# The reset gate's product with the low part of the state, moved behind the first two input products

**Trace summary.** The page is one execution under the profiler, slowest core; times in us unless marked ns, Lnnn a source line. Parts: engine busy times, 40 slices in busy tenths (PEclk is TensorE's granted clock), DMA queues, the critical chain, the costliest instruction groups (busy, mean ns, idle before and its releaser), DMA issues.

```text
span 1514.3 us, 30138 instructions
## 1 busy us (share of the span) xinstructions
PE 1450.0 (96%) x10506; PEld 1159.4 (77%) x10506; DVE 1235.8 (82%) x2930; ACT 1142.6 (75%) x2142; POOL 647.4 (43%) x873
## 2 busy tenths in 40 slices
PE   4789999999999999999999999999999999999995
PEld 2567888878887878877778778878878888788774
DVE  4688888888888888888888888888888888888753
ACT  2587888788778778778778777878877887887652
POOL 1134435444434545434554434444444344544442
PEclk8799999999999999999999999999999999999997
DMA  3000001100000010000000100000010001000000
GB/s 97 21 22 22 22 15 29 29 22 22 28 29 14 21 35 21 21 14 28 27 21 21 35 21 14 28 28 21 21 35 22 15 29 29 22 8 15 9 7 14
DMA packets 57095, 36.07 MB, mean 24 GB/s; under 512 B 2368, under 2 KB 52672, under 8 KB 57024
## 3 DMA queue, kind: packets, MB, share of 16 engines
q1 hardware_dynamic: 55728, 33.76, 7.6%
q10 hardware_dynamic: 1296, 1.38, 0.3%
HBM read 26.68 MB, written 8.45 MB: 23 GB/s over the span
## 4 chain that ended last, share of the span: by engine, by line
PE 88%; DVE 7%; ACT 2%; issue 2%; POOL 0%; DMA 0%; DVEq 0%; ACTq 0%; POOLq 0%
PE P L362 9%; PE P L485 9%; PE P L490 8%; PE P L491 7%; PE P L439 6%; PE P L451 4%; PE P L505 3%; PE P L502 3%; PE P L521 2%; PE P L520 2%; PE P L522 2%; PE P L519 2%; PE P L512 2%; PE P L498 2%; PE P L503 2%; PE P L381 2%
## 5 line engine op out<-in xcount | busy, mean ns | idle before, releaser
L916 POOL TENSOR_TENSOR ZH<-ZG,HT 128x512 f32<-128x512 f32 x160 | 205.5, 1285 | 488.9 <-ACT ZG L764 488.8
L911 POOL TENSOR_TENSOR HTL<-HT,HTH 128x512 fp32r<-128x512 f32 x160 | 205.3, 1287 | 222.6 <-DVE HTH L1150 191.6
L490 PE MATMUL P<-HTH,WHHH 128*128 128x512 f32 x480 | 219.2, 457 | 0.2
L491 PE MATMUL P<-HTH,WHHL 128*128 128x512 f32 x480 | 190.0, 396 | 0.0
L1098 DVE TENSOR_TENSOR SC<-P,ADJT 128x1024 f32<-128x1024 f32 x128 | 156.1, 1219 | 27.2 <-PE P L439 26.8
L764 ACT ACTIVATE ZG<-P,BRZ 128x512 f32<-128x512 f32 x160 | 109.7, 686 | 70.4 <-PE P L522 68.5
L745 ACT ACTIVATE SC<-SC 128x1024 f32<-128x1024 f32 x128 | 136.1, 1063 | 32.0 <-DVE SC L1098 30.7
L706 ACT ACTIVATE HA<-XA,SHIFT,RSTD 128x128 f32<-128x128 f32 x256 | 110.4, 488 | 50.7 <-POOL SHIFT L905 50.7
L759 ACT ACTIVATE R<-P,BRZ 128x512 f32<-128x512 f32 x160 | 109.1, 695 | 50.0 <-PE P L505 48.9
L1131 DVE SCALAR_TENSOR_TENSOR P<-P,SMALL,R 128x512 f32<-128x512 f32 x160 | 119.2, 754 | 33.0 <-ACT R L759 31.7
L485 PEld LDWEIGHTS P<-A,H 128*128 128x128 f32 x1024 | 129.0, 192 | 21.0 <-ACT H L775 12.6
(11 more groups left out here) (122 smaller groups left out, 3808.4 us busy)
## 6 DMA issues: line engine op xcount, KB each, us to landing
XIN<-in_x SPq DMA_DIRECT2D x32, 256.0 KB, 3.1
ADJ<-in_adj SPq DMA_DIRECT2D x32, 256.0 KB, 3.0
CAP<-cap_dram SPq DMA_DIRECT2D x32, 256.0 KB, 3.3
out<-OUT SPq DMA_DIRECT2D x32, 256.0 KB, 2.5
ZH<-in_w2t ACTq DMA_DIRECT2D x1, 256.0 KB, 5.8
B1R<-in_b1r ACTq DMA_DIRECT2D x1, 256.0 KB, 6.5
SQUARE<-in_square ACTq DMA_DIRECT2D x1, 192.0 KB, 4.1
R<-in_wiht ACTq DMA_DIRECT2D x1, 192.0 KB, 4.8
```

What stands on the lines that cost most here:

```text
L490: pe.matmul(bank[:, :, :], WHHH[:, c, :], S.HTH[:, :, :], start=True, stop=False)
L491: pe.matmul(bank[:, :, :], WHHL[:, c, :], S.HTH[:, :, :], start=False, stop=False)
L911: pool.tensor_tensor(S.HTL[:, :, :], S.HT[:, :, :], S.HTH[:, :, :].bitcast(F32), ALU.subtract).then_inc(S.s_htl, 1)
L916: pool.tensor_tensor(S.ZH[:, :, :], S.ZG[:, :, :], S.HT[:, :, :], ALU.mult)\
```

**Old kernel.**

- median of 3 runs: 1517.36 us (1516.36 to 1519.41)
- profiled execution: 1516.5 us, span 1514.3 us
- TensorE matmul busy: 1450.0 us, 96%
- VectorE busy: 1235.8 us, 82%
- ScalarE busy: 1142.6 us, 75%
- GpSimd busy: 647.4 us, 43%

**Computes.**

```python
def _gru_cell(m, h, w_ih, w_hh, b_ih, b_hh):
    gi = m @ w_ih.T + b_ih
    gh = h @ w_hh.T + b_hh
    i_r, i_z, i_n = jnp.split(gi, 3, axis=-1)
    h_r, h_z, h_n = jnp.split(gh, 3, axis=-1)
    r = jax.nn.sigmoid(i_r + h_r)
    z = jax.nn.sigmoid(i_z + h_z)
    n = jnp.tanh(i_n + r * h_n)
    return (1.0 - z) * n + z * h
...
for l in range(weight.shape[0]):
    m = jnp.einsum('bnd,de->bne', h, weight[l])
    agg = jnp.einsum('bij,bid->bjd', A, m)
    h = _gru_cell(agg, h, w_ih, w_hh, b_ih, b_hh)
```

**Patch.** The product of the low part of the state with the reset gate's weights leaves the end of `reset_hidden` and goes into `reset_input`, behind the two products with AGH and ahead of the one with AGL. Its wait for the low part goes with it. All operands, shapes and counts stay.

```diff
 
                 pe.wait_ge(S.s_hth, LAYERS * i + l + 1)
                 hidden_high(gated(S, l), 0, S)
-                pe.wait_ge(S.s_htl, LAYERS * i + l + 1)
-                pe.matmul(gated(S, l)[:, :, :], WHHH[:, 0, :], S.HTL[:, :, :], start=False, stop=False)
 
             def reset_input(S, i, l):
                 pe.wait_ge(S.s_agh, LAYERS * i + l + 1)
                 pe.matmul(gated(S, l)[:, :, :], VH[:, l, 0, :], S.AGH[:, :, :], start=False, stop=False)
                 pe.matmul(gated(S, l)[:, :, :], VL[:, l, 0, :], S.AGH[:, :, :], start=False, stop=False)
+
+                pe.wait_ge(S.s_htl, LAYERS * i + l + 1)
+                pe.matmul(gated(S, l)[:, :, :], WHHH[:, 0, :], S.HTL[:, :, :], start=False, stop=False)
                 pe.wait_ge(S.s_agl, LAYERS * i + l + 1)
```

**Outcome.** Run time stayed within half a per cent, down by 0.12%.

The kernel after takes 1516.61 us (median; 1514.87 to 1519.25), that before, beside it, 1518.41 us (1516.36 to 1520.16): ratio 0.9988, 95% interval 0.9983 to 0.9994, so 1.8 us less.

The account below looks back on a forecast made before the run. The prediction took TensorE to bound the kernel, so only waits could change. Its sum, 0.4 + 3.2 - 0.6, gave 3.0 us less: 1514.4 us, with a range of 1508 to 1519 us.

Parts of the forecast that it names:

- TensorE bounds the kernel, and a moved product costs the same where it goes: TensorE's chain is 88% matmuls in one fixed order; 160 moved products keep slots of 0.23 us, so only waits can change.
- Where the aggregate stands ahead of both halves of its gate, the last product's wait for AGL stays: In the same step, work between aggregate and last product is the same in either order, so the wait stays.
- Where an aggregate stands between the halves of another slot's gate (slot first, step 0), 0.2 us a round go, 3.2 us in all: Slot second, step 3: aggregate starts 0.23 us sooner, its last product waits about 0.2 us less; 3.2 us over sixteen rounds.
- about 0.2 us of the wait go: Slot second, step 3: of the last product's 0.34 us wait for AGL, about 0.2 us vanish each round.
- Waits for AGH grow and are swallowed: Waits for AGH, 1.5 us in 4, may grow by up to a slot each, mostly swallowed ahead of AGL.
- The 0.6 us that the sum took off for them: Loss of 0.6 us in the forecast sum, set against the gains where waits for AGH may grow.
- The way to the other side: Input products wait for AGH about 0.23 us in two places of each round, adding 7.4 us: 1525 us; slower given 0.13.
- The 0.4 us of the one wait for the state's low part: At the moved product's old place, its single wait for GpSimd's low part goes: a sure gain of 0.4 us.

**Why the prediction was right in its total and wrong in its place.**

**The main cause.** The change moves ten products of a round, one for each of five recurrent steps in each of two slots, `first` and `second`, and the gain comes from one of them. Slot first's product of step 4 used to run ahead of the attention products of slot second; moved behind them, it lets them start 0.24 us sooner against TensorE's other work. The norm that hangs on them, over VectorE, GpSimd and ScalarE, comes sooner by as much, and with it ScalarE's copy of the state, which stands behind that norm in ScalarE's list. The aggregate of slot second, step 2 (the product of the state with the adjacency), finds this copy ready and takes 0.81 us from its start to the next product, in place of 0.91 us. With that one product moved the kernel took 1516.80 us against 1518.16 us, with the other nine moved 1518.70 us; with no product moved and the copy put ahead of the norm, 1516.61 us.

In what follows AGH is the high part of an aggregate, a copy by ScalarE, and AGL the low part, VectorE's subtraction behind it; the last product of a reset gate needs AGL. The halves of a gate are its products with the state and, behind them, its products with the aggregate.

**TensorE bounds the kernel, and a moved product costs the same where it goes: right.** Each takes 0.23 us in either place, and with the nine products moved that have no effect on that copy a round was 89.46 us against 89.44 us before.

**Where the aggregate stands ahead of both halves of its gate, the last product's wait for AGL stays: right.** Two waits of a round are of this kind: 0.51 us before and 0.48 us after (slot first, step 2), and 0.23 us in both (slot second, step 0).

**Where an aggregate stands between the halves of another slot's gate (slot first, step 0), 0.2 us a round go, 3.2 us in all: wrong.** This term was nearly the whole sum. With that product alone moved, a round was 89.48 us, no shorter than the 89.44 us before. Its first half holds: the aggregate of slot second, step 3, does start sooner, 0.69 us in place of 0.93 us behind the product with the state's high part. The step that failed is the next one, "about 0.2 us of the wait go": that an aggregate done sooner brings its AGL sooner. With that product alone moved the last product waited 0.34 us for AGL, as before, and in the kernel with all ten moved the stretch from the product with the high part to the one behind the last product takes 4.56 us, as before. ScalarE's timeline shows what sets AGH, and through it AGL. Before, from its copy of slot second's state to the AGH of the aggregate in question:

```profile
778.82 0.59 ACT L775 COPY H<-P 128x512 f32<-128x512 f32 x1 [0.52 <-PE P L362]
...
781.71 0.59 ACT L755 CAST AGH<-P 128x512 fp32r<-128x512 f32 x1
```

After, with all that lies between:

```profile
779.64 0.59 ACT L776 COPY H<-P 128x512 f32<-128x512 f32 x1 [0.52 <-PE P L362]
780.12 0.88 ACT L707 ACTIVATE HA<-XIN,SHIFT,RSTD 128x128 f32<-128x128 f32 x2
780.90 0.57 ACT L756 CAST AGH<-P 128x512 fp32r<-128x512 f32 x1
781.36 1.27 ACT L741 ACTIVATE YTH<-P,SMALL 128x512 fp32r<-128x512 f32 x2
782.51 0.59 ACT L756 CAST AGH<-P 128x512 fp32r<-128x512 f32 x1
```

ScalarE is busy without a gap from the copy of the state (779.64) to the second AGH, that of the aggregate in question (782.51), 2.87 us; before, it was 2.89 us. The copy that opens this run waits for a transposition on TensorE (L362) that stands ahead of the moved product in either kernel, so the move does not touch it: AGH starts 2.85 us behind the product with the high part before (781.71 - 778.86) and 2.84 us after (782.51 - 779.67). AGH was late because ScalarE had other work first, and TensorE's head start turned into waits. The Trainium skill, "TensorE: Matmul & The Clock Gate", section "Architectural detail: the array is 16× 32×32, not 1× 128×128", says that ScalarE and VectorE take their work strictly in order; these rows agree.

**Waits for AGH grow and are swallowed: right.** They grew from 1.5 us in 4 to 7.9 us in 20, and with the nine products moved that make them the kernel lost nothing that can be measured. The 0.6 us that the sum took off for them came with no working, and no run shows it. The way to the other side, that such waits come on top in two places of each round, 7.4 us in all, did not come either: they came in one place, 0.29 us in a round, inside the stretch that takes 4.56 us as before.

**The 0.4 us of the one wait for the state's low part:** the wait is gone, but it lay at 1444.56 us, in the pipeline's emptying. From the last aggregate of slot second, step 2, to their ends the traces of the six kernels run from 120.2 to 121.9 us, so whether 0.4 us was gained there stays open.

**The total.** Forecast were 3.0 us, measured 1.8 us, in the range and on the forecast side, but that is luck: the term of 3.2 us gave nothing, and the gain came by a mechanism for which the sum had no term. A stage that stood between the two halves was looked at only if it was an aggregate, and only against the waits that the list names. The attention products were not followed to the end of their chain.

**What to carry to other kernels.**

When one instruction of a bounding engine moves, write down every stage that it has passed and follow each one's results through the other engines' lists to the place where the bounding engine asks for them: the gain may appear several microseconds later, in another part of the computation. Before a hole counts as won, see whether the late operand's engine was idle ahead of it; if it was busy with earlier items of its list, an earlier request moves the wait and does not shorten it. Judge such a change by start-to-start time over many rounds, and once the late operand is known, try the order of the engine that makes it: here that alone gave the same.

**What was not expected of the hardware.**

A late operand cost 0.1 us a round and stood as no idle time on any row. Before, the weight load of the aggregate of slot second, step 2, at 678.02 us carries no wait, and only the matmul group is longer, 1.16 us in place of 1.06 us. What was lost is the load's head start, 0.01 us in place of 0.11 us ahead of its matmul. The other way round, the load at 780.28 us of the kernel after carries a wait of 0.18 us, and its aggregate started 0.24 us sooner behind the product with the high part than before. The Trainium skill, "TensorE: Matmul & The Clock Gate", says in the section named above that TensorE's queue can pull weight loads ahead of matmuls under way; the trace agrees where the operand was there in time: after, the load starts at 678.93 us, while the group that began at 678.61 us runs to 679.21 us.

The list of waits misled both ways: nine moved products took 3.6 us off the waits for AGL (17.9 to 14.3 us) and gained nothing, one moved product left them at 18.1 us and brought 0.10 us a round.

The profiled launches reach the same aggregate between 230.82 and 233.30 us, whatever the kernel, a spread larger than the whole effect; the length of a round, the mean of ten, told kernels apart that differ by 0.1 us. The trace with only slot first's product of step 4 moved comes from a launch of 1518.36 us, longer than the 1516.5 us of the trace before, and its rounds are 0.10 us shorter all the same.
